# The reciprocal of v in a linear-attention mix, taken on ScalarE by Ln, Exp and Sign

### What does this kernel compute?

```python
q, k, v = jnp.split(qkv3, 3, axis=2)
q = jax.nn.relu(q)
k = jax.nn.relu(k)
vk = jnp.einsum('ngdl,ngel->ngde', v, k)
out = jnp.einsum('ngde,ngdl->ngdl', vk, q)      # = v * sum(k) * q
out = out / (jnp.sum(v, -1, keepdims=True) + ATT_EPS)   # the sequence length is 1: v / (v + eps)
```

```python
msg = h_prime[src] * alpha[:, :, None]
out = jax.ops.segment_sum(msg, trg, num_segments=n)
```

### What was edited?

Three things change. ScalarE now writes |v + eps| instead of v + eps, then exp(-ln|v + eps|) into the PSUM bank that held k, then the sign of v + eps into the buffer of k, once `mix` has read k (`qk_ready`). VectorE no longer runs a reciprocal: `mix` is split, and its second half, the new `ratio`, multiplies v by the sign, takes one Newton step with the value from ScalarE, and multiplies by v and by q. The one-hot of the next group moves out of `messages` into `targets_of`, which runs between `mix` and `ratio`. And the two register values of a group are read by one call of `values_load_multi_w_load_instructions` in place of two `value_load`.

```diff
--- before.py
+++ after.py
@@ -512,7 +512,11 @@
                 need(act, s["no2_ready"], t - 1)
                 chain.link(A.activation(e[:, 0:1], nd["fsq"][:, t:t + 1], ACT.Ln))
                 chain.link(A.activation(e[:, 1:2], e[:, 0:1], ACT.Exp, scale=0.5, bias=lneps[:, 0:1]))
-                A.activation(vbuf[t % 2], b_v[:, :], ACT.Identity, bias=e[:, 1:2]).then_inc(s["eps_ready"], 1)
+                chain.link(A.activation(vbuf[t % 2], b_v[:, :], ACT.Abs, bias=e[:, 1:2]))
+                chain.link(A.activation(b_k[:, :], vbuf[t % 2], ACT.Ln))
+                A.activation(b_k[:, :], b_k[:, :], ACT.Exp, scale=-1.0)
+                act.wait_ge(s["qk_ready"], t + 1)
+                A.activation(kbuf[t % 2], b_v[:, :], ACT.Sign, bias=e[:, 1:2]).then_inc(s["eps_ready"], 1)
 
             def batch_norm(r):
                 pair, chunks, _, cols = round_of(r)
@@ -1140,8 +1144,9 @@
             tile_of, more_of = {}, {}
 
             def load_window(g):
-                tile_of[g] = dve.value_load(tab[0:1, g:g + 1, 0], min_val=0, max_val=NT - 1)
-                more_of[g] = dve.value_load(tab[0:1, g:g + 1, 1], min_val=0, max_val=NPAD // P)
+                _, values = nc.values_load_multi_w_load_instructions(tab[0:1, g, :], engines=[mybir.EngineType.DVE], min_val=0, max_val=NT - 1,
+                                                                          skip_runtime_bounds_check_because="targets are node numbers")
+                tile_of[g], more_of[g] = values
 
             def drained(ins):
                 dve.drain()
@@ -1206,11 +1211,15 @@
                 return V.tensor_tensor(out_, keys[:, :, None].broadcast_to([P, ch, P]),
                                        b_seg[par][:, ROWC:ROWC + P][:, None, :].broadcast_to([P, ch, P]), ALU.is_equal)
 
-            def messages(g):
+            def targets_of(g):
 
                 ch, par = CHUNKS[g], g % 2
                 dve.wait_ge(s["exp_done"], g + 1)
                 onehot(oh[par][:, 0:ch, :], key[:, g, 0:ch], par, ch)
+
+            def messages(g):
+
+                ch, par = CHUNKS[g], g % 2
                 parts = [(P, slice(0, EC))] if ch == EC else [(P, slice(0, REST)), (PART, slice(REST, REST + 1))]
                 for rows, cs in parts:
                     V.tensor_tensor(mxe[0:rows, cs, :], mxe[0:rows, cs, :], exps(par)[0:rows, cs, :], ALU.max)
@@ -1292,6 +1301,7 @@
                 V.tensor_tensor(ip[rows, 1:MC + 1, q * 32:(q + 1) * 32], wpw[rows],
                                 mixvec[rows, 2, :][:, :, None].broadcast_to([32, MC, 32]), ALU.mult)
             V.memset(lneps[:, :], math.log(ATT_EPS / ATANH_MAX))
+            targets_of(0)
             messages(0)
             dve.wait_ge(s["var_mm"], 1)
             dz = b_z[:, 8:8 + 2 * MC:2]
@@ -1309,6 +1319,7 @@
             V.tensor_tensor(baff[:, 1, :], mixvec[:, 1, :], tiny[:, 12:18], ALU.subtract).then_inc(s["baff_ready"], 1)
             scores(1)
             window(2)
+            targets_of(1)
 
 
             A2 = ATANH_MAX ** 2
@@ -1322,10 +1333,17 @@
                 link(V.tensor_reduce(ksum[:, :], kbuf[par].rearrange("p (g d) -> p g d", d=32), AX.X, ALU.add))
                 V.scalar_tensor_tensor(out=qbuf[par].rearrange("p (g d) -> p g d", d=32), in0=b_q[:, :].rearrange("p (g d) -> p g d", d=32),
                                        scalar=0.0, in1=ksum[:, :, None].broadcast_to([P, 16, 32]), op0=ALU.max, op1=ALU.mult).then_inc(s["qk_ready"], 1)
+
+            def ratio(t):
+
+                par = t % 2
+                y = b_k[:, :]
                 dve.wait_ge(s["eps_ready"], t + 1)
-                link(V.reciprocal(vbuf[par], vbuf[par]))
+                link(V.tensor_tensor(b_v[:, :], b_v[:, :], kbuf[par], ALU.mult))
+                link(V.tensor_tensor(vbuf[par], vbuf[par], y, ALU.mult))
+                link(V.scalar_tensor_tensor(out=vbuf[par], in0=vbuf[par], scalar=-2.0, in1=y, op0=ALU.add, op1=ALU.mult))
                 link(V.tensor_tensor(b_v[:, :], vbuf[par], b_v[:, :], ALU.mult))
-                V.tensor_tensor(qbuf[par], qbuf[par], b_v[:, :], ALU.mult).then_inc(s["o_ready"], 1)
+                V.scalar_tensor_tensor(out=qbuf[par], in0=b_v[:, :], scalar=-1.0, in1=qbuf[par], op0=ALU.mult, op1=ALU.mult).then_inc(s["o_ready"], 1)
 
             def with_bias(t):
                 V.scalar_tensor_tensor(out=mixed[:, t], in0=mixed[:, t], scalar=nd["rs"][:, t:t + 1], in1=bres[:, :].rearrange("p (c n) -> p c n", c=KC),
@@ -1370,6 +1388,10 @@
                     window(g + 2)
                 if 0 <= t < NT:
                     mix(t)
+                if g + 1 < NG:
+                    targets_of(g + 1)
+                if 0 <= t < NT:
+                    ratio(t)
                 if g == NA + MIX0 + 1:
                     scale_in(slice(0, NA))
                 if g == NA + MIX0 + 2:
```

### Where does the old version spend its time?

One profiled execution on the slowest core, in us unless ns is written; L12 is line 12 of the kernel. 1 busy time (PEld: TensorE's weight loads), 2 busy tenths in 40 slices (PEclk: granted clock), 3 DMA queues, 4 the chain that ended last, 5 costly groups with the idle time before them and its releaser, 6 DMA issues.

```text
span 1118.3 us, 14947 instructions
## 1 busy us (share of the span) xinstructions
PE 958.2 (86%) x5195; PEld 827.0 (74%) x5195; DVE 789.0 (71%) x1394; ACT 508.0 (45%) x1016; POOL 377.2 (34%) x408
## 2 busy tenths in 40 slices
PE   0998798888889888779556589999999999999996
PEld 0776677777778777667444378899887989898996
DVE  6787669888888988988988845675555555455553
ACT  1200143543444354344331246656645666766663
POOL 0043777777767677676666000000000000000000
PEclk9987899989899899898877679999999999999999
DMA  7332454444444344344475100000000000000012
GB/s 219 111 103 60 134 139 123 136 135 125 123 126 131 109 131 134 100 129 130 108 229 157 31 29 1 1 1 1 29 1 29 1 29 1 29 1 1 1 38 78
DMA packets 51371, 89.34 MB, mean 80 GB/s; under 512 B 10454, under 2 KB 34346, under 8 KB 51277
## 3 DMA queue, kind: packets, MB, share of 16 engines
q0 software_dynamic: 18768, 52.88, 17.3%
q1 hardware_dynamic: 32509, 35.27, 10.1%
HBM read 81.42 MB, written 6.68 MB: 79 GB/s over the span
## 4 chain that ended last, share of the span: by engine, by line
PE 48%; DVE 33%; issue 7%; ACT 7%; POOL 2%; DMA 1%; DVEq 1%; ACTq 0%; SPq 0%; POOLq 0%
PE bank L888 12%; PE bank L889 12%; PE bank L890 12%; DVE G L1218 8%; DVE U L1326 7%; ACT junk L506 4%; PE bank L727 2%; PE bank L698 2%; DVE sums L1224 2%; POOL G L444 2%; DVE oh L1206 2%; DVE bank L1327 1%; DVE U L1323 1%; PE bank L768 1%; DVE ksum L1322 1%
## 5 line engine op out<-in xcount | busy, mean ns | idle before, releaser
L444 POOL DMA_INDIRECT G<-projected_rows,src_l x391 | 373.8, 956 | 233.1 <-issue 113.9
L1489 DVE TENSOR_TENSOR hil<-hid,hil 128x1024 fp32r<-128x1024 f32 (+2 forms) x112 | 122.0, 1089 | 202.7 <-ACT hil L639 202.7
L631 ACT ACTIVATE hid<-bank,faff 128x512 f32<-128x512 f32 (+2 forms) x224 | 158.9, 722 | 152.6 <-PE bank L890 150.6
L768 PE MATMUL bank<-G,oh 128*128 128x264 f32 x782 | 194.5, 408 | 35.9 <-DVE G L1218 35.0
L768 PEld LDWEIGHTS bank<-G,oh 128*128 128x128 f32 x782 | 155.6, 201 | 70.3 <-DVE G L1218 42.4
L888 PE MATMUL bank<-ew,hil 128*128 128x256 f32 (+1 forms) x400 | 113.7, 284 | 1.5 <-DVE feat_rows L1501 1.5
L889 PE MATMUL bank<-ew,hil 128*128 128x256 f32 (+1 forms) x400 | 113.3, 283 | 0.0
L890 PE MATMUL bank<-ew,hil 128*128 128x256 f32 (+1 forms) x400 | 113.1, 283 | 0.0
L639 ACT CAST hil<-hid 128x1024 fp32r<-128x1024 f32 (+2 forms) x112 | 105.3, 940 | 9.8 <-ACT hid L631 0.4
L1218 DVE TENSOR_TENSOR G<-G,bank 128x3072 f32<-128x3072 f32 (+1 forms) x33 | 109.1, 3307 | 0.0
L888 PE MATMUL bank<-frh,ew 128*128 128x512 f32 (+2 forms) x224 | 85.8, 383 | 9.9 <-DVE frl L1465 9.8
(11 more groups left out here) (292 smaller groups left out, 1657.7 us busy)
## 6 DMA issues: line engine op xcount, KB each, us to landing
dstb<-targets SPq DMA_DIRECT2D x32, 384.0 KB, 3.8
G<-projected_rows,src_l POOLq DMA_INDIRECT x391, 2.8
projected_rows<-sums SPq DMA_DIRECT2D x25, 132.0 KB, 2.7
x_in<-in_x SPq DMA_DIRECT2D x3, 1024.0 KB, 8.5
U<-in_x SPq DMA_DIRECT2D x24, 128.0 KB, 4.1
out<-feat_rows SPq DMA_DIRECT2D x24, 128.0 KB
TT<-in_W SPq DMA_DIRECT2D x8, 256.0 KB, 2.9
wqkv<-in_W SPq DMA_DIRECT2D x8, 256.0 KB, 3.0
```

The source lines that it names most:

```text
L444: g.indirect_dma_start(out=G[slot][:, c, :], out_offset=None, in_=table[:, :], in_offset=bass.IndirectOffsetOnAxis(ap=src_l[:, grp, c:c + ...
L631: A.activation(hid[layer][:, m, 0:cols], bank[2 * layer + m][:, 0:cols], ACT.Relu, bias=faff[:, 2 * layer + 1, j:j + 1], scale=faff[:, 2 * ...
L768: ins = T.matmul(b_seg[g % 2][:, 0:ROW], oh[g % 2][:, c, :], G[g % SLOTS][:, c, :], start=(c == 0), stop=(c == ch - 1))
L1489: V.tensor_tensor(hidl[layer][par][:, :, 0:cols], hid[layer][:, :, 0:cols], hidh[layer][par][:, :, 0:cols].bitcast(F32), ALU.subtract).the ...
```

### How long did it take before?

| what | value |
|---|---|
| time, median of 3 | 1117.71 us (1115.94 to 1118.15) |
| the profiled execution's own time | 1120.21 us |
| its span in the profile | 1118.3 us |
| TensorE (PE) busy | 958.2 us, 86% |
| VectorE (DVE) busy | 789.0 us, 71% |
| ScalarE (ACT) busy | 508.0 us, 45% |
| GpSimd (POOL) busy | 377.2 us, 34%; its 391 gathers 373.8 us, with 113.9 us of issue between them |
| mean granted TensorE clock | 0.928 of full speed |

### What did the forecast say?

VectorE was taken to set the roughly 16.5 us turn while tiles are mixed. 1117.7 - 24 (exchange) + 2 (TensorE) - 1 (register read) gave 1095 us, between 1084 and 1108 us.

### What happened to the run time?

The kernel now needs 2.5% less time.

The changed kernel takes 1089.61 us (median of 8, 1085.72 to 1091.21) against 1117.20 us (median of 8) for the kernel before: a ratio of 0.9749, 95% interval 0.9734 to 0.9764, 27.6 us faster. The profiled execution took 1088.47 us, its span is 1086.5 us.

A forecast was written before the change was run, and what follows sets the result against it.

The forecast's parts named there:

- The exchange of a reciprocal of 3.35 us for three passes: VectorE, per tile: 1.25 us less work, about 0.3 us of new waiting, 0.95 us net; 24 us over 25 tiles.
- The one-hot hides ScalarE's part: Tile turns: VectorE's 3.1 us, including the one-hot, covers nearly all of ScalarE's 3.4 us; about 0.3 us of waiting stays.
- The shorter register read saves nothing in turns with a tile: VectorE, tile turns: a shorter read only lengthens the wait for ScalarE's squares, so it saves nothing there.
- Elsewhere the forecast allowed 1 us: Turns without a tile: the shorter register read saves perhaps 1 us in all.
- 2 us taken off for TensorE: Turns with two rounds of channels: TensorE has little spare time, so the expected saving was reduced by 2 us.
- The way to a slower kernel: ScalarE: Abs or Sign outside the loaded set, two reloads per tile at 1.28 us, 40 us on top, 1158 us.

### Why was the prediction right, and which sizes were off?

The kernel went from 1117.2 to 1089.6 us; the forecast was 1095 us, by this mechanism. The main cause is that VectorE, which sets the pace of the loop while tiles are mixed, has 1.0 us less to run and wait for per tile: the 24 turns from the first tile to the last went from 397.5 to 372.9 us, 24.6 us of the 31.8 us between the two profiled executions. The exchange alone shows it: between two kernels that both have the one-hot in its new place and the two register reads, one with the reciprocal and one with ScalarE's part and the three passes, the time goes from 1114.2 to 1092.9 us and the 24 turns from 395.1 to 373.1 us.

- **The exchange of a reciprocal of 3.35 us for three passes.** Forecast: 1.25 us less work, 0.3 us of new waiting, 0.95 us net and 24 us in all. Measured: passes of 0.69 us, a new wait of 0.18 us, 1.02 us per turn. With the one-hot moved but the reciprocal kept, a turn takes 16.46 us, so the exchange accounts for 0.92 us of it and the one-hot's place alone for 0.1, which the forecast had not. That the total came out at the forecast's 24 us is in part luck, for small errors cancel: the wait is 0.12 us shorter than forecast and the one-hot's place adds 0.1 us, but the added passes follow one another every 0.73 us, not 0.70, and the overlap of 0.08 us between the one-hot and the instruction behind it is gone.
- **The one-hot hides ScalarE's part.** VectorE builds the next group's one-hot matrix (1.74 us) while ScalarE works off Abs, Ln, Exp and Sign. This was the step that the forecast hung on, and it holds. With the one-hot put back in its old place the kernel took 1129.6 us, 1.1% slower than the kernel before: VectorE then waits 1.83 us per tile for ScalarE. The exchange pays only together with something to run meanwhile.
- **The shorter register read saves nothing in turns with a tile.** It holds: with the two reads put back, 24 turns took 373.1 us against 372.9, because VectorE then waits that much less for ScalarE's squares. Elsewhere the forecast allowed 1 us; the whole kernel showed 3.3 us, of which the trace finds 1.9 us behind the last tile; the rest is not settled, since the time to the first tile differs by 3 us between executions of the same code. This term was too small.
- **2 us taken off for TensorE.** This term was wrong: in the turns with a tile VectorE waits for the registers, for ScalarE and once, for 0.3 us, for a gather, never for TensorE. TensorE waits for VectorE there, 37.0 us in 16 times against 51.5 in 21 (24 turns each, before and after):

```profile
PE bank L821 <- DVE U L1328: 51.5, 21, 3.8
```

```profile
PE bank L825 <- DVE U L1346: 37.0, 16, 4.4
```

- **The way to a slower kernel, a reload of ScalarE's functions for Abs and Sign.** It did not come: the five loads of 1.28 us before are five loads after, none of them while tiles are mixed.

So the forecast of 1095 us was 5.4 us too high: 2 us for TensorE that were not due, 3.3 - 1 = 2.3 us of register reads, and about 1 us that is left. Half of that is the kernel before, which the forecast took at 1117.7 us and which more executions put at 1117.2; the rest is no more than rounding and scatter. The 3.5 us that the profiled execution gains ahead of the first tile cannot be put down to the change: with only ScalarE's Sign left out, and the same code up to there, the first tile began at 149.6 us, as in the kernel before.

VectorE's waits in the changed kernel, 140 to 555 us (us in total, times, longest), tell what a next step would meet; of the gathers' 8.0 us only 0.3 us fall into the 24 turns:

```profile
DVE tiny L1331 <- ACT junk L506: 35.8, 25, 1.5
DVE htmp L1163 <- issue: 15.3, 27, 0.9
DVE zed L1180 <- DMA G<-projected_rows,src_l: 8.0, 3, 6.6
DVE bank L1342 <- ACT U L519: 4.4, 25, 0.2
```

The wait for the squares is now the largest, 1.4 us a tile. And GpSimd, which waited 30.6 us for TensorE in these turns before, waits hardly at all. Its waits, in the kernel before 150 to 548 us, in the changed kernel 150 to 520 us:

```profile
POOL G L444 <- issue: 86.5, 283, 0.5
POOL G L444 <- PE bank L768: 30.6, 13, 6.1
```

```profile
POOL G L444 <- issue: 88.4, 289, 0.7
POOL G L444 <- PE bank L772: 0.9, 3, 0.3
```

In these 370 us of the changed kernel 293 gathers ran for 280.6 us, and their issue took the 88.4 us: 1.26 us a gather, 15.1 us for the twelve of a group, with GpSimd occupied nearly throughout. The turn is at 15.54 us, so by this estimate some 0.4 us per turn is left before the gathers set the pace. With ScalarE's Sign left out, at 15.40 us a turn, VectorE's waits for gathers in the 24 turns had grown from 0.3 to 1.9 us.

### What carries over to other kernels?

A slow operation may be exchanged for several fast ones on another engine if the engine that sets the pace has independent work to run in the meantime; put that work between the request and the use, and count whether it is as long as the other engine's chain. Without it the same exchange made this kernel slower. Before counting a saving, look at what ends the next wait on that engine: a shorter register read ahead of a wait for ScalarE only made the wait longer.

### What did the runs show of the hardware?

A reciprocal of 128 x 512 fp32 elements takes VectorE 3353 ns, and a two-input pass over the same elements 686 to 700 ns, also with one operand in PSUM: a factor of 4.8 to 4.9. The Trainium skill ("VectorE: DVE Perf Modes", section "The TRN2 errata") gives an fp32 `tensor_tensor` addition as (N+151)/0.96 ns, 691 ns at 512 columns; the products here took 686 to 700 ns, which agrees. Reading two register values by two instructions left VectorE idle for 1.25 us, by one call 0.56 to 0.62 us. On ScalarE Abs and Sign with a bias per partition over 512 columns took 687 and 682 ns, the Identity in their place before 688 ns, and Ln and Exp without one 602 and 582 ns: at the same operands the three functions with a bias lie within 6 ns of one another, and the two without one are about 0.1 us shorter.
